# Reordering the second audio side of a two-batch cross-attention kernel: its sum of squares, its norms and its scratch buffer

## The chip, the cores and the metric

The kernel runs on all 8 cores of one Trainium2 chip. Every core computes two of the 16 batches, and no core talks to another. The metric is the device time in microseconds (us) of the slowest core. Each core has five engines with queues of their own, each worked off in order: TensorE (PE, with its weight loads shown as PEld), VectorE (DVE), ScalarE (ACT), GpSimd (POOL) and SyncE (SP, which only issues transfers here). They meet through semaphores.

## The reference

For each batch there are 512 rows of text `x` (512 wide) and 512 rows of audio `ctx` (384 wide).

```
text_p  = x   @ W_text  + b_text            # 512 x 512
audio_p = ctx @ W_audio + b_audio           # 512 x 512
Q = layer_norm(text_p,  g1, beta1)
K = layer_norm(audio_p, g2, beta2)
V = audio_p
alpha = softmax(Q @ K.T / sqrt(512))
y = (alpha @ V) @ W_out + b_out
out = layer_norm(y + x, g_out, beta_out)
```

Everything is float32.

## The kernel before

**Numbers.** A float32 product is made of three passes over operands that are cut into a high part (`_hi`, a rounded copy made by ACT, or by a converting transfer of POOL) and a rest (`_lo`, the difference, made by DVE): high by high, high by rest, rest by high. So every operand of PE has an ACT or DMA step and a DVE step in front of it. Each matmul is 128 by 128 by 512 columns.

**Layout.** Projections are computed transposed, one chunk `c` of 128 hidden features by 512 rows, four chunks to a side. A `Side` object holds the names of one side (`text` or `audio`): `raw[b][c]` the projection of batch `b`, `squares`, `hi`, `lo`, and `stats[b]`, a 128 by 512 buffer in which the inverse standard deviations of the rows stand. The weights are centred beforehand, so the projection has a mean of zero and a layer norm needs the sum of squares alone.

**One layer norm**, for a side and a batch: `add_bias` (L554 on ACT, L763 on DVE) takes the projection out of PSUM; `square` (L517, ACT) squares each chunk; `add_squares` (L779, DVE) adds the four chunks in three additions, each waiting for the one before it; then the sum over the 128 partitions, by a matmul with ones for text (`sum_text_squares`, L328, PE) and by an all-reduce for audio (`sum_audio_squares`, L1024, POOL); `inverse_deviation` (L525 Ln and L528 Exp, ACT) writes `stats`; `norm` (L785, DVE, four chunks) multiplies in place by gain and `stats`; `normed_hi` (L533, ACT) and `normed_lo` (L792, DVE) cut the result. For the second batch `add_bias` of text chunk `c` waits until `normed_lo` of the first batch's chunk `c` has read the buffer that it overwrites.

**PSUM** is 8 banks: `S` is the first four, `R` the others. `stats` of text is in `R[3]`, `stats` of audio in `S[3]` for both batches. The second text projection is made in `S`, and later the transposed probabilities of batch 0 are made in `S[0]` to `S[3]`. So the Ln of the second audio side waits until the text projection has left `S[3]` (`text.biased`, L524), and the transpose into `S[3]` waits until the second audio side is normed (L376).

**Attention of a batch.** `scores(b, t)` (PE, L253) for four tiles `t` of 128 rows; `score_max` (DVE: L798 the maximum, L800 the bias of the exponential); `exps` (ACT, L538, with its row sums read out by an accumulator instruction); `transpose_probs0(t)` (PE, L366) waits for `exps(0, t)`; `probs_hi` (ACT, L482) and `probs_lo` (DVE, L731); then products with the context (L399, L400, L403, L253) and with the output weights (L419, L474). Between the transposes of tile 2 and of tile 3 PE runs `sum_text_squares(1)`. `context_lo0(t)` (DVE, L731, 128 by 384) is the rest part of the context rows, which the products after the transposes need.

**Order.** It is written out by hand, one list of calls to an engine. In the stretch that the change touches (about 48 to 77 us), PE runs the second text projection, the scores of batch 0 and the transposes. DVE runs, in order: the additions of the first text side's squares, `context_lo0(0)` and `(1)`, the first text norms with their rests, `add_squares(audio, 1)`, the last `add_bias` of the second text side, and then the four `score_max(0, t)` with the second audio norms, additions and rests between them. ACT runs the first text side's high parts, the biases and squares of the second text side, and then the four `exps(0, t)`, with `inverse_deviation(audio, 1)` behind the first and `normed_hi(audio, 1, c)` behind the others. POOL issues the transfers that add the residual row (`add_residual(0)`, `(1)`, L1061, needed by `residual_sum1` on ACT, L573, and by the output rows), and then runs the all-reduce of the second audio side.

`res_parts` is a 128 by 512 buffer in SBUF that is free once its own all-reduce into `res_sum` is done (`s_ressum`).

Of the kernel before, what the change touches and what calls it, by code (L numbers as in the profile page):

```python
# [14 lines left out]
def cross_attention(nc, x_rows, x_cols, ctx_rows, ctx_cols, w_text, w_audio, w_audio_t, w_out, vectors, b_out,  # L15
# [13 lines left out]
    KH = H // P  # L29
# [16 lines left out]
    with ctx:  # L46
# [106 lines left out]
        class Side:  # L153


            def __init__(self, name, inT, in_hi, in_lo, w_hi, w_lo, chunks, raw, squares, hi, lo, bias, g, beta,
# [12 lines left out]
        text = Side("text", xT_in, xT_hi, xT_lo, wt_hi, wt_lo, KH, q_raw_of, q_squares, qT_hi_of, qT_lo_of, 0, G1,  # L169
                    BETA1, (R, S), (R[3], R[3]))  # L170
        audio = Side("audio", cT_in, cT_hi, cT_lo, wa_hi, wa_lo, KD, k_raw_of, k_squares, kT_hi_of, kT_lo_of, 1, G2,
                     BETA2, (S, R), (S[3], S[3]))

        s_smm, s_smax, s_sbias, s_exp, s_pinv = (
            sem("scores_product"), sem("scores_max"), sem("scores_bias"), sem("exp_made"), sem("p_inv_made"))
# [67 lines left out]
        def _(pe):  # L243
# [126 lines left out]
            def transpose_probs0(t):  # L370

                pe.wait_ge(s_exp, t + 1)
                for j in range(T):
                    if t == 0:
                        pe.wait_ge(text.biased, done(1, KH, j))
                    if t == 0 and j == 3:  # L376
                        pe.wait_ge(audio.normed, 2 * KH)
                    transpose_prob(t, j)

            def transpose_probs1():  # L380
# [99 lines left out]
        def _(act):  # L480
# [38 lines left out]
            def inverse_deviation(side, b):  # L519

                sums = audio.squares[:, 1, :] if side is audio else text.stats[b][:, :]
                act.wait_ge(side.summed, done(b, 1, 0))
                if b and side is audio:
                    act.wait_ge(text.biased, 2 * KH)  # L524
                nc.scalar.activation(side.stats[b][:, :], sums, ACT.Ln, scale=1.0 / H,  # L525
                                     bias=consts[:, EPSILON, 0:1]).then_inc(side.log_made, 1)
                act.wait_ge(side.log_made, done(b, 1, 0))
                nc.scalar.activation(side.stats[b][:, :], side.stats[b][:, :], ACT.Exp,  # L528
                                     scale=-0.5).then_inc(side.rstd_made, 1)

            def normed_hi(side, b, c):
                act.wait_ge(side.normed, done(b, KH, c))
                nc.scalar.activation(side.hi[b][c], side.raw[b][c], ACT.Identity,  # L533
                                     bias=cols[:, side.beta, c:c + 1]).then_inc(side.hi_made, 1)
# [135 lines left out]
            normed_hi(text, 0, 3)  # L670
            add_bias(text, 1, 1)
            add_bias(text, 1, 2)
            for c in range(KH):
                square(text, 1, c)
            exps(0, 0)
            inverse_deviation(audio, 1)
            exps(0, 1)
            normed_hi(audio, 1, 0)
            exps(0, 2)
            normed_hi(audio, 1, 1)  # L680
            normed_hi(audio, 1, 2)
            exps(0, 3)
            for j in range(T):
# [43 lines left out]
        def _(dve):  # L727
# [199 lines left out]
            add_squares(text, 0)  # L927
            normed_lo(audio, 0, 2)
            normed_lo(audio, 0, 3)
            context_lo0(0)  # L930
            context_lo0(1)
            for c in range(KD):
                norm(text, 0, c)
            normed_lo(text, 0, 0)
            norm(text, 0, 3)
            for c in range(1, KH):
                normed_lo(text, 0, c)
            add_squares(audio, 1)
            add_biases(text, 1, (3,))
            add_squares(text, 1, (1,))  # L940
            score_max(0, 0)
            context_lo0(2)
            context_lo0(3)
            add_squares(text, 1, (2,))
            score_max(0, 1)
            for c in range(2):
                norm(audio, 1, c)
            score_max(0, 2)
            for c in (2, 3):
                norm(audio, 1, c)  # L950
            add_squares(text, 1, (3,))
            normed_lo(audio, 1, 0)
            score_max(0, 3)
            normed_lo(audio, 1, 1)
            normed_lo(audio, 1, 2)
            inverse_sums(0)
            for j in range(T):
                probs_lo(0, j)
# [44 lines left out]
        def _(pool):  # L1003
# [74 lines left out]
            second_x_hi()  # L1078
            context_hi(0)
            finish_residual_row()  # L1080
            add_residual(0)
            add_residual(1)
            sum_audio_squares(1)
            context_hi(1)
            rest_context_rows1()
            scale_shift0(0)
# [56 lines left out]
```

## Time and profile before

| | us |
|---|---|
| median of 3 runs | 137.43 |
| lowest and highest run | 136.99 and 138.07 |
| profiled execution, its own time | 137.13 |
| its span, first to last instruction, slowest core | 134.8 |
| span of the other seven cores | 133.6 to 134.8 |
| PE busy | 127.3 (94%) |
| DVE busy | 91.4 (68%) |
| ACT busy | 82.1 (61%) |
| POOL busy | 35.0 (26%) |

The profile shows one execution on the slowest core. The profiled execution took 137.13 us, 2.3 us more than its span. Rows of a timeline give a start, a duration, the engine, the line and operation with output and inputs, the count of instructions put together in the row, and in brackets the idle time ahead of it and what ended it. On DVE and ACT an instruction may begin a little before the record of the one ahead of it ends; the step from one start to the next is what an instruction takes of its engine.

### The profile page before, as it was taken

To read this page: it belongs to the slowest core of one execution; us is meant where nothing else is said; L and a number is where in the kernel's file an instruction comes from. 1 tells how busy PE (TensorE), PEld (TensorE's weight loads), DVE (VectorE), ACT (ScalarE), POOL (GpSimd) and SP (SyncE) were. 2 spreads that over 40 slices of the span, in tenths; PEclk is the share of its full clock that TensorE was granted. 3 is DMA by queue.
4 is the path that set the end of the run, shared out by engine and by line. 5 is a ranking of instruction groups with operands and counts; after the bars stand their busy time and mean duration, and the time that the engine had idled before them with its cause. 6 is when DMAs were issued, how large, how long until landed. Compare 5 with 4: busy or idle time off the path is not lost.

```text
span 134.8 us, 1534 instructions; the slowest of 8 cores (133.6 to 134.8 us)
## 1 busy us (share of the span) xinstructions
PE 127.3 (94%) x509; PEld 106.1 (79%) x509; DVE 91.4 (68%) x154; ACT 82.1 (61%) x169; POOL 35.0 (26%) x35
## 2 busy tenths in 40 slices
PE   7899999999999999999999899999999999999930
PEld 7788888888888887888888588888888988888820
DVE  0538974989999368599999869657432583222781
ACT  3569718999996370796275777670674623733460
POOL 2001000089700070003600000100799000683430
PEclk9998888888888888888888888888888888888885
DMA  4999999998499929990000167080002200022224
GB/s 116 196 294 323 298 187 303 359 325 299 119 299 237 300 52 187 194 193 16 0 0 0 35 139 215 5 233 0 0 0 78 78 0 5 0 78 78 78 78 156
DMA packets 8118, 18.71 MB, mean 139 GB/s; under 512 B 944, under 2 KB 1712, under 8 KB 7728
## 3 DMA queue, kind: packets, MB, share of 16 engines
q1 hardware_dynamic: 6336, 13.52, 33.0%
q0 software_dynamic: 1632, 4.98, 17.5%
q10 hardware_dynamic: 144, 0.13, 0.3%
q8 instruction: 4, 0.07, 0.2%
q14 instruction: 2, 0.02, 0.0%
HBM read 14.43 MB, written 2.10 MB: 123 GB/s over the span
## 4 chain that ended last, share of the span: by engine, by line
PE 91%; DMA 3%; ACT 2%; DVE 1%; issue 0%; DVEq 0%; ACTq 0%
PE bank L253 37%; PE bank L279 14%; PE bank L419 12%; PE bank L298 9%; PE bank L345 7%; PE bank L366 3%; DMA k_raw<-in_w_audio 3%; PE bank L474 2%; PE bank L328 2%; PE bank L399 1%; PE bank L318 1%; PE bank L403 1%; PE bank L321 1%; PE bank L400 1%; PE bank L317 1%; ACT wa_hi L487 1%
## 5 line engine op out<-in xcount | busy, mean ns | idle before, releaser
L1024 POOL PARTITION_ALL_REDUCE k_squares<-k_squares x2 | 6.5, 3246 | 29.3 <-DVE k_squares L779 29.3
L538 ACT ACTIVATE probs<-bank,s_bias 128x512 f32<-128x512 f32 x8 | 5.5, 688 | 12.4 <-DVE s_bias L800 12.4
L731 DVE TENSOR_TENSOR cT_lo<-bank,cT_hi 128x512 fp32r<-128x512 f32 x6 | 4.2, 692 | 8.9 <-ACT cT_hi L482 8.9
L419 PE MATMUL bank<-wv_hi,cT_hi 128*128 128x512 f32 x21 | 9.2, 437 | 0.0
L419 PE MATMUL bank<-wv_lo,cT_hi 128*128 128x512 f32 x21 | 9.1, 433 | 0.0
L419 PE MATMUL bank<-wv_hi,cT_lo 128*128 128x512 f32 x21 | 9.1, 433 | 0.0
L798 DVE TENSOR_REDUCE s_max<-bank 128x1 f32<-128x512 f32 x8 | 5.5, 685 | 5.1 <-PE bank L253 5.1
L253 PE MATMUL bank<-pT_hi,c_hi 128*128 128x512 f32 x20 | 8.7, 433 | 0.0
L253 PE MATMUL bank<-pT_lo,c_hi 128*128 128x512 f32 x20 | 8.7, 433 | 0.0
L253 PE MATMUL bank<-pT_hi,c_lo 128*128 128x512 f32 x20 | 8.7, 433 | 0.0
L1067 POOL TENSOR_TENSOR y<-y,cT_in 128x512 f32<-128x512 f32 x4 | 5.1, 1281 | 11.4 <-ACT y L568 11.4
L533 ACT ACTIVATE qT_hi<-q_raw,cols 128x512 fp32r<-128x512 f32 x8 | 5.6, 722 | 3.0 <-DVE q_raw L785 3.0
L785 DVE SCALAR_TENSOR_TENSOR q_raw<-q_raw,cols,bank 128x512 f32<-128x512 f32 x8 | 5.6, 741 | 2.0 <-ACT bank L528 2.0
L253 PE MATMUL bank<-xT_hi,qT_hi 128*128 128x512 f32 x16 | 6.9, 433 | 0.0
L253 PE MATMUL bank<-kT_hi,qT_lo 128*128 128x512 f32 x16 | 6.9, 433 | 0.0
L253 PE MATMUL bank<-kT_lo,qT_hi 128*128 128x512 f32 x16 | 6.9, 433 | 0.0
L253 PE MATMUL bank<-xT_lo,qT_hi 128*128 128x512 f32 x16 | 6.9, 433 | 0.0
L253 PE MATMUL bank<-xT_hi,qT_lo 128*128 128x512 f32 x16 | 6.9, 433 | 0.0
L253 PE MATMUL bank<-kT_hi,qT_hi 128*128 128x512 f32 x16 | 6.9, 433 | 0.0
L1038 POOL DMA_DIRECT2D c_hi<-in_ctx_rows x2 | 1.2, 576 | 20.2 <-PE bank L253 20.2
L1029 POOL TENSOR_TENSOR c_lo<-c_in,c_hi 128x384 fp32r<-128x384 f32 x4 | 3.9, 1002 | 8.3 <-issue 8.3
L779 DVE TENSOR_TENSOR q_squares<-q_squares 128x512 f32<-128x512 f32 x6 | 5.7, 958 | 0.4 <-ACT q_squares L517 0.2
(168 smaller groups left out, 372.6 us busy)
## 6 DMA issues: line engine op xcount, KB each, us to landing
c_in<-in_ctx_rows SPq DMA_DIRECT2D x2, 768.0 KB, 8.7
c_hi<-in_ctx_rows POOLq DMA_DIRECT2D x2, 768.0 KB, 6.5
y<-in_w_out SPq DMA_DIRECT2D x4, 256.0 KB, 7.8
q_raw<-in_w_text SPq DMA_DIRECT2D x4, 256.0 KB, 11.5
xT_in<-in_x_cols SPq DMA_DIRECT2D x4, 256.0 KB, 11.5
probs<-in_x_cols SPq DMA_DIRECT2D x4, 256.0 KB, 12.7
y<-in_x_rows SPq DMA_DIRECT2D x1, 1024.0 KB, 9.6
pT_hi<-in_x_cols POOLq DMA_DIRECT2D x1, 1024.0 KB, 6.4
```

The costliest lines, as they stand in the source:

```text
L253: last = nc.tensor.matmul(psum, l, r, start=(k == 0 and n == 0), stop=(k == chunks - 1 and n == 2))
L279: last = nc.tensor.matmul(audio.banks[b][c][:, :], l, r, start=(k == 0 and n == 0), stop=(k == KD - 1 and n == 2))
L298: last = nc.tensor.matmul(R[c][:, :], l, r, start=(k == 0 and n == 0), stop=(k == KH - 1 and n == 2))
L345: last = nc.tensor.matmul(S[i][:, :], l, r, start=(k == 0 and n == 0), stop=(k == KH - 1 and n == 2))
L419: last = nc.tensor.matmul(R[t][:, :], l, r, start=(k == 0 and n == 0), stop=(k == KD - 1 and n == 2))
L533: nc.scalar.activation(side.hi[b][c], side.raw[b][c], ACT.Identity, bias=cols[:, side.beta, c:c + 1]).then_inc(side.hi_made, 1)
L538: nc.scalar.activation(probs[:, t, :], scores_bank[b][t][:, :], ACT.Exp, scale=SCALE, bias=s_bias[:, t:t + 1], accum_out=p_sum[:, t:t + 1] ...
L779: nc.vector.tensor_tensor(side.squares[:, 0, :], side.squares[:, 0, :], side.squares[:, c, :], ALU.add).then_inc(side.added, 1)
L785: nc.vector.scalar_tensor_tensor(out=side.raw[b][c], in0=side.raw[b][c], scalar=cols[:, side.g, c:c + 1], in1=side.stats[b][:, :], op0=ALU ...
L798: nc.vector.reduce_max(s_max[:, t:t + 1], scores_bank[b][t][:, :], AX.X).then_inc(s_smax, 1)
L1024: nc.gpsimd.partition_all_reduce(audio.squares[:, 1, :], audio.squares[:, 0, :], P, bass.bass_isa.ReduceOp.add).then_inc(audio.summed, 1)
L1067: nc.gpsimd.tensor_tensor(y0[:, t, :], y0[:, t, :], go_row, ALU.mult).then_inc(s_yg, 1)
```

## The change

- `stats` of the second audio side is `res_parts` (SBUF) in place of `S[3]` (PSUM). With it the transpose into `S[3]` loses its wait for the second audio norms, and the Ln waits for `s_ressum` in place of `text.biased`.
- DVE: `add_squares(audio, 1)` goes ahead of the first text norms, where `context_lo0(0)` and `(1)` stood. The four `norm(audio, 1, c)` go directly behind the first text rests, ahead of the last `add_bias` and of all maxima. The additions, rests and `context_lo0` between the maxima are dealt out anew.
- ACT: `inverse_deviation(audio, 1)` goes ahead of the second text side's squares; each `normed_hi(audio, 1, c)` for `c` of 0 to 2 stands directly behind `exps(0, c)`.
- POOL: `sum_audio_squares(1)` goes ahead of both `add_residual` transfers.

The number of instructions is the same on each engine; PE loses one wait.

```diff
         audio = Side("audio", cT_in, cT_hi, cT_lo, wa_hi, wa_lo, KD, k_raw_of, k_squares, kT_hi_of, kT_lo_of, 1, G2,
-                     BETA2, (S, R), (S[3], S[3]))
+                     BETA2, (S, R), (S[3], res_parts))
...
-                    if t == 0 and j == 3:
-                        pe.wait_ge(audio.normed, 2 * KH)
                     transpose_prob(t, j)
...
                 if b and side is audio:
-                    act.wait_ge(text.biased, 2 * KH)
+                    act.wait_ge(s_ressum, 1)
...
             add_bias(text, 1, 2)
+            inverse_deviation(audio, 1)
             for c in range(KH):
                 square(text, 1, c)
             exps(0, 0)
-            inverse_deviation(audio, 1)
+            normed_hi(audio, 1, 0)
             exps(0, 1)
-            normed_hi(audio, 1, 0)
+            normed_hi(audio, 1, 1)
             exps(0, 2)
-            normed_hi(audio, 1, 1)
             normed_hi(audio, 1, 2)
             exps(0, 3)
...
             normed_lo(audio, 0, 3)
-            context_lo0(0)
-            context_lo0(1)
+            add_squares(audio, 1)
             for c in range(KD):
                 norm(text, 0, c)
             normed_lo(text, 0, 0)
             norm(text, 0, 3)
             for c in range(1, KH):
                 normed_lo(text, 0, c)
-            add_squares(audio, 1)
+            for c in range(KH):
+                norm(audio, 1, c)
             add_biases(text, 1, (3,))
             add_squares(text, 1, (1,))
             score_max(0, 0)
+            add_squares(text, 1, (2, 3))
+            context_lo0(0)
+            score_max(0, 1)
+            normed_lo(audio, 1, 0)
+            normed_lo(audio, 1, 1)
+            context_lo0(1)
+            score_max(0, 2)
+            normed_lo(audio, 1, 2)
             context_lo0(2)
+            score_max(0, 3)
             context_lo0(3)
-            add_squares(text, 1, (2,))
-            score_max(0, 1)
-            for c in range(2):
-                norm(audio, 1, c)
-            score_max(0, 2)
-            for c in (2, 3):
-                norm(audio, 1, c)
-            add_squares(text, 1, (3,))
-            normed_lo(audio, 1, 0)
-            score_max(0, 3)
-            normed_lo(audio, 1, 1)
-            normed_lo(audio, 1, 2)
             inverse_sums(0)
...
             finish_residual_row()
+            sum_audio_squares(1)
             add_residual(0)
             add_residual(1)
-            sum_audio_squares(1)
             context_hi(1)
```

## Rows read from the trace of the kernel before

**Rows 1.** The page: busy time by engine, and PE's granted clock in 40 slices.

```profile
PE 127.3 (94%) x509; PEld 106.1 (79%) x509; DVE 91.4 (68%) x154; ACT 82.1 (61%) x169; POOL 35.0 (26%) x35
...
PEclk9998888888888888888888888888888888888885
```

**Rows 2.** The page: chain that ended last, share of the span by engine.

```profile
PE 91%; DMA 3%; ACT 2%; DVE 1%; issue 0%; DVEq 0%; ACTq 0%
```

**Rows 3.** Waits of PE, the last of three: us in total, times, longest.

```profile
PE bank L399 <- ACT pT_hi L482: 0.4, 1, 0.4
```

**Rows 4.** Timeline of PE and its weight loads, 74 to 76 us.

```profile
74.23 1.23 PE L328 MATMUL bank<-q_squares,ones 128*128 128x512 f32 x2
...
75.18 0.52 PEld L366 LDWEIGHTS bank<-ident,probs 128*128 128x128 f32 x4 [0.73 <-ACT probs L538]
75.28 0.70 PE L366 MATMUL bank<-ident,probs 128*128 128x128 f32 x4
```

**Rows 5.** Timeline of DVE, 52 to 63 us.

```profile
52.27 1.02 DVE L731 TENSOR_TENSOR c_lo<-c_in,c_hi 128x384 fp32r<-128x384 f32 x2
55.27 2.06 DVE L785 SCALAR_TENSOR_TENSOR q_raw<-q_raw,cols,bank 128x512 f32<-128x512 f32 x3 [1.98 <-ACT bank L528]
57.25 0.74 DVE L792 SCALAR_TENSOR_TENSOR qT_lo<-q_raw,cols,qT_hi 128x512 fp32r<-128x512 f32 x1
...
60.56 2.28 DVE L779 TENSOR_TENSOR k_squares<-k_squares 128x512 f32<-128x512 f32 x3
```

**Rows 6.** Timeline of POOL: the residual's issue, and both all-reduces of audio squares.

```profile
27.42 3.26 POOL L1024 PARTITION_ALL_REDUCE k_squares<-k_squares  x1 [15.42 <-DVE k_squares L779]
...
49.77 1.32 POOL L1061 DMA_DIRECT2D y<-res_sum  x1 [13.12 <-DMA res_sum<-in_b_out]
...
62.93 3.24 POOL L1024 PARTITION_ALL_REDUCE k_squares<-k_squares  x1 [10.54 <-DVE k_squares L779]
```

**Rows 7.** Timeline of DVE during these all-reduces.

```profile
27.98 0.75 DVE L763 TENSOR_SCALAR cT_in<-bank,bias_cols 128x512 f32<-128x512 f32 x1 [0.66 <-ACT cT_in L554]
...
63.41 2.31 DVE L779 TENSOR_TENSOR q_squares<-q_squares 128x512 f32<-128x512 f32 x1
```

**Rows 8.** Timeline of ACT, 60 to 75 us.

```profile
60.66 1.66 ACT L517 ACTIVATE q_squares<-q_raw 128x512 f32<-128x512 f32 x3
...
67.22 0.69 ACT L525 ACTIVATE bank<-k_squares,consts 128x512 f32<-128x512 f32 x1
67.94 0.58 ACT L528 ACTIVATE bank<-bank 128x512 f32<-128x512 f32 x1
68.89 0.69 ACT L538 ACTIVATE probs<-bank,s_bias 128x512 f32<-128x512 f32 x1 [0.37 <-DVE s_bias L800]
...
69.57 0.71 ACT L533 ACTIVATE xT_hi<-cT_in,cols 128x512 fp32r<-128x512 f32 x1
...
74.36 0.69 ACT L538 ACTIVATE probs<-bank,s_bias 128x512 f32<-128x512 f32 x1 [1.36 <-DVE s_bias L800]
```

**Rows 9.** Timeline of DVE, 66 to 70 us.

```profile
66.43 1.03 DVE L731 TENSOR_TENSOR c_lo<-c_in,c_hi 128x384 fp32r<-128x384 f32 x2
67.38 0.69 DVE L779 TENSOR_TENSOR q_squares<-q_squares 128x512 f32<-128x512 f32 x1
67.98 0.69 DVE L798 TENSOR_REDUCE s_max<-bank 128x1 f32<-128x512 f32 x1
68.70 0.15 DVE L800 TENSOR_SCALAR s_bias<-s_max 128x1 f32<-128x1 f32 x1
68.77 1.40 DVE L785 SCALAR_TENSOR_TENSOR cT_in<-cT_in,cols,bank 128x512 f32<-128x512 f32 x2
```

**Rows 10.** Timeline of ACT: the first reader of the residual sum.

```profile
86.61 0.62 ACT L573 ACTIVATE k_squares<-xT_in 128x512 f32<-128x512 f32 x1
```

**Rows 11.** Windows behind the last matmul: busy by engine, granted clock, DMA share, GB/s.

```profile
129.20:130.00 0.80, 0.00 (x0) 0.00 (x0) 0.76 (x2) 0.36 (x2) 0.19 (x1) 0.81 0.72 274
...
131.00:132.00 1.00, 0.00 (x0) 0.00 (x0) 0.83 (x2) 0.00 (x0) 0.00 (x0) 0.71 0.32 123
```

## The prediction, made before the change was run

> **What bounds the kernel now.** I read the page's busy shares first: PE works 94% of the span, at a granted clock that is 1.00 for the first slices and about 0.8 from then on [rows 1]. Then the chain of waits: 91% of the path that sets the end is PE's own work [rows 2]. Then PE's waits: only three, two of them at the very start and the last 0.4 us long, behind the first `pT_hi` [rows 3]. Nothing else holds PE. So a reordering of DVE, ACT and POOL can give almost nothing back: the 0.4 us at most. It can cost, wherever it makes an operand later than PE wants it. The question is thus which hand-over to PE has no room, and the timeline of PE and its weight loads answers it: the weight load of the fourth tile's transposes starts at 75.18, released by `exps(0, 3)` after 0.73 us of waiting, and the transposes follow at 75.28 [rows 4]. PE itself was covered by the sum of the text squares, two matmuls that start at 74.23 and whose record ends at 75.46, so PE passed from one to the other without a gap and the cover is used up, to 0.2 us at most. I take 0: any later `exps(0, 3)` delays PE one for one, and everything behind is PE work without gaps. I therefore replay the changed order up to that exponential, which now starts at 74.36 [rows 8].
>
> **The change, part by part.** I count a step from one start to the next.
>
> Steps, from the rows: context rest 0.48 (66.43 to 67.38 for two), addition 0.60, maximum 0.72 to its bias, which takes 0.15, the next instruction 0.07 behind the bias's start, and norm, rest and bias 0.66 each (1.40 for two of 0.74) [rows 9]. A chained pair of additions is 0.79 apart ((2.28 - 0.69) / 2) [rows 5, 9]. On ACT an exponential with its accumulator takes 0.68 (68.89 to 69.57), `normed_hi` 0.71, Ln to Exp 0.72, Exp 0.58 [rows 8]. From an end to a waiting engine's start I take 0.04 (the bias ends at 68.85, its exponential starts at 68.89) [rows 8, 9].
>
> *Additions ahead of the first text norms.* Three take 2.28 us: 52.27 to 54.55. The two context rests that leave took 1.02, and DVE then idled 1.98 until the first norm at 55.27 [rows 5]. So this fits with 0.7 us over and costs nothing; without the cover it would cost up to 1.3.
>
> *All-reduce.* POOL starts it at 54.6 instead of 62.93 and is done at about 57.9, long before ACT asks for it at 60.66. That also ends a loss: the addition that began at 63.41 took 2.31 instead of 0.69 while the all-reduce ran [rows 6, 7]. DVE gains 1.6 us there. What now runs beside the all-reduce are text norms, which read one operand from SBUF and one from PSUM; the nearest row, a PSUM read at 27.98 inside the first all-reduce, took its usual 0.75 [rows 7], so I take no delay; the upper bound is in the second rival. The first text rest, with two SBUF operands, starts at 57.25 [rows 5]. The blocked addition ended at 65.72, so its own 0.69 began at 65.03, 2.1 us into the all-reduce; shifted, that is 56.7, before 57.25: no delay.
>
> The Trainium skill (SBUF — State Buffer, section Who interferes with whom) says that a DVE instruction with two SBUF inputs contends with a GpSimd instruction that reads SBUF, and that the loser blocks for the whole instruction. By the letter the rest at 57.25 would stand until 57.9 and the sum below would be 0.6 larger; the row disagrees on the length, since the addition ended 0.45 us before the all-reduce's record did.
>
> *Residual transfers.* Both issues move behind the all-reduce, from 49.77 to about 57.9, 8 us later; their first reader starts at 86.61 [rows 6, 10]. Before, it stood 37 us behind the issue, now 29: nothing. POOL has nothing else queued behind them until the context of batch 1.
>
> *Inverse deviation early.* ACT reaches it at 60.66, where the squares began [rows 8]; the four text biases ahead of it wait for DVE's rests and stay where they are. Ln and Exp: 60.66 + 0.72 + 0.58 = 61.96. Writing to SBUF instead of PSUM I price between 0 and 0.1 more for both (the SBUF-to-SBUF rows are 0.71 for `normed_hi`, 0.69 for this Ln), and take 0. The wait on `s_ressum` is long met.
>
> *Norms of audio ahead of the maxima.* This is the expensive step. DVE comes free at 60.56 [rows 5] and now stands at the first `norm(audio, 1, 0)` until 62.00: 1.44 us idle, with the last text bias and all maxima queued behind it. Then 4 norms 2.64, bias 0.66, addition 0.60: 65.90. First maximum: bias of the exponential ends at 65.90 + 0.72 + 0.15 = 66.77, DVE free at 66.69. Two additions 0.79 + 0.60 and a context rest 0.48: 68.56. Second maximum: bias ends at 69.43, DVE free at 69.35; before, it ended at 68.85 [rows 9]. So at this point the change is 0.6 us late, although the squares were added early and the block is gone.
>
> *The new alternation.* From here each round is a closed loop: `exps(0, 1)` (0.04 + 0.68), then `normed_hi(audio, 1, 1)` (0.71), then on DVE the rest that waits for it (0.04 + 0.66), a context rest (0.48), the next maximum (0.72) and its bias (0.15): 3.48 us to a round. The bias of tile 2 ends at 69.43 + 3.48 = 72.91, that of tile 3, through `normed_hi(audio, 1, 2)`, at 76.39, and `exps(0, 3)` starts at 76.43. In the old order DVE had all the norms, additions and rests between the maxima free of such a wait, since the rest of chunk 1 and 2 stood behind the last maximum. DVE now idles about 0.9 and 1.5 us in the loops.
>
> *PE's removed wait.* The transpose into `S[3]` did not stand in PE's waits [rows 3]: nothing gained. The transposes of tile 2 will wait about 0.1 us for `exps(0, 2)`; this is swallowed by the larger wait behind it.
>
> **Sum.** 76.43 - 74.36 = 2.1 us of later `exps(0, 3)`, with no room at PE, and nothing behind it that could return it. The profiled execution took 137.13, so 139.2; its time lies 0.3 below the median, from which it would be 139.5. I say 139.4. Errors in the steps (some 25 of them, 0.02 each) and the spread of the runs before (136.99 to 138.07) give this case 138.8 to 140.1.
>
> **Rivals.**
>
> *PE's clock gives the pause back (not slower).* Place: behind the pause of 2 us that PE gets before the fourth tile's transposes. The clock was 1.00 in the first slices and then about 0.8 [rows 1]; if the pause set it back to 1.00, a quarter more columns would pass, 0.19 us returned in each us. Two thirds returned (1.4 us) is the deciding point, 7 us at 1.00; then 137.4 to 138.3. Against it: when PE rested behind the last matmul, the clock stayed at 0.81 and then fell [rows 11]. 5%.
>
> *Text norms blocked by the all-reduce.* If one operand from SBUF is enough to be blocked, the norm of 55.27 starts at 56.7, 1.5 us late (if the block outlasts what the old addition showed, the first rest alone stands, 0.6). All that follows on DVE and ACT shifts with it: 140.0 to 139.4 + 1.5 = 140.9. PE's first scores still have their operands: the first rest would end at 59.5, scores start at about 60. For it: the 2.31 of the addition; against it: the 0.75 of the PSUM read [rows 7]. 8%.
>
> *The pause lowers the clock.* PE has nothing from 129.2 on; the clock is 0.81 until 130 and 0.71 on average in 131 to 132 [rows 11], so it falls to its lower level (1.2 GHz, 0.50) some 2 to 2.5 us behind the last matmul; the new pause is 2.0 us. At 0.50 each us of the old work costs 0.6 us more; how long it would last no row shows, and I take 1 to 3 us: 140 to 141.3. 6%.
>
> The Trainium skill (TensorE: Matmul & The Clock Gate, section Part 1: The HAM clock gate) states that idleness of the PE halves its clock until it has been busy again; the tail agrees that rest halves it.
>
> *The replay is too long.* If ACT and DVE hand over sooner than I count, or the old exponential had unseen room at PE, the stall is about 1 us: 138.4, within 1% or just above. 11%.
>
> The forecast keeps 70%.
>
> **Range and chances.** 138.4 takes in the short-replay case's centre, 140.9 the blocked norms; outside lie the clock rising, some of the clock falling and half of the short replay, under 20%. One per cent, 1.4 us, is about what a measurement can tell from no change; 138.8 is that line. Slower: the forecast, the blocked norms, the fallen clock and a little of the short replay, 0.84. Within 1%: most of the short replay, and most of the clock that rises, 0.13. Faster by over 1% would need a mechanism that takes PE's own work away, and only the clock could: 0.03.
>
> **What the changed profile would show.** The all-reduce at about 54.6, DVE's text norms at 0.74 still; DVE idle about 1.4 us ahead of the audio norms at 62; L792 of chunk 1 and 2 waiting for ACT's L533; `exps(0, 3)` at about 76.4; a wait of PE (or its weight load) of about 2 us for L538 ahead of the fourth transposes. Wrong would be an exponential at 76.4 with PE not waiting, a DVE that is not idle at 60.6, or a clock other than 0.81 behind the pause.

## The result, and the profile after

The changed kernel took **140.86 us** (median of 4 runs, 140.42 to 141.47) against 137.53 (4 runs, 136.99 to 138.07) for the kernel before beside it: a ratio of **1.0246, 95% interval 1.0189 to 1.0302**, 3.3 us slower. That it is slower is clear of the noise; whether by more than 2% the interval leaves open. A ratio with an interval, here and below, leaves out runs in which half of the chip's cores lag at a lower granted clock, so it need not be the quotient of the two medians beside it. The prediction was 139.4, slower. The direction and the place were right; the loss is two thirds larger than the 2.0 forecast. Its profiled execution took 140.42 us with a span of 138.2 on core 2.

The page of the changed kernel (busy time, granted clock in 40 slices, the chain by engine), its waits of PE, and the cores:

```profile
PE 129.4 (94%) x509; PEld 106.7 (77%) x509; DVE 90.0 (65%) x154; ACT 81.7 (59%) x169; POOL 34.7 (25%) x35
...
PEclk9999888888888888888888668888888888888886
...
PE 70%; ACT 10%; DVE 8%; DMA 5%; issue 3%; SPq 1%; DVEq 0%; ACTq 0%
...
PE bank L366 <- ACT probs L536: 1.7, 1, 1.7
...
core 0: 136.2 us, clock 0.826
core 1: 137.8 us, clock 0.818
core 2: 138.2 us, clock 0.817
core 3: 138.1 us, clock 0.817
core 4: 136.4 us, clock 0.823
core 5: 136.7 us, clock 0.822
core 6: 137.1 us, clock 0.820
core 7: 137.0 us, clock 0.822
```

Against [rows 1 to 3] three things are new. PE has a wait of 1.7 us for the exponential in front of the fourth transposes. The chain is no longer 91% PE: it runs back from that wait through ACT and DVE. And PE is 2.1 us *busier* with the same 509 matmuls, and two digits of its clock are 6 among 8s. The cores fall into two groups: 0 and 4 to 7 end at 136.2 to 137.1, 1 to 3 at 137.8 to 138.2. Before, all eight lay within 133.6 and 134.8.

**The replay came out.** DVE after, in the stretch of [rows 5, 9] (start, duration, instruction, idle ahead of it):

```profile
52.61 2.28 DVE L777 TENSOR_TENSOR k_squares<-k_squares 128x512 f32<-128x512 f32 x3
55.62 2.06 DVE L783 SCALAR_TENSOR_TENSOR q_raw<-q_raw,cols,bank 128x512 f32<-128x512 f32 x3 [0.73 <-ACT bank L526]
57.60 0.75 DVE L790 SCALAR_TENSOR_TENSOR qT_lo<-q_raw,cols,qT_hi 128x512 fp32r<-128x512 f32 x1
...
62.42 2.08 DVE L783 SCALAR_TENSOR_TENSOR cT_in<-cT_in,cols,res_parts 128x512 f32<-128x512 f32 x3 [1.42 <-ACT res_parts L526]
...
71.34 0.75 DVE L790 SCALAR_TENSOR_TENSOR xT_lo<-cT_in,cols,xT_hi 128x512 fp32r<-128x512 f32 x1 [0.80 <-ACT xT_hi L531]
...
74.81 0.75 DVE L790 SCALAR_TENSOR_TENSOR xT_lo<-cT_in,cols,xT_hi 128x512 fp32r<-128x512 f32 x1 [1.46 <-ACT xT_hi L531]
```

and ACT's exponentials, for [rows 8]:

```profile
69.92 0.69 ACT L536 ACTIVATE probs<-bank,s_bias 128x512 f32<-128x512 f32 x1 [1.28 <-DVE s_bias L798]
...
73.39 0.69 ACT L536 ACTIVATE probs<-bank,s_bias 128x512 f32<-128x512 f32 x1 [2.08 <-DVE s_bias L798]
...
76.85 0.69 ACT L536 ACTIVATE probs<-bank,s_bias 128x512 f32<-128x512 f32 x1 [2.08 <-DVE s_bias L798]
```

This core reaches the stretch 0.35 us later than the one before (55.62 for 55.27), and everything is read against that. DVE idles 1.42 us ahead of the audio norms, then 0.80 and 1.46 in the two loops; the exponentials are 3.47 and 3.46 apart; the last one starts at 76.85, which is 76.85 - 74.36 - 0.35 = 2.14 us late.

**What came on top.** PE after, around the fourth transposes, and then two-microsecond windows of the same core (busy by engine with counts, then the granted clock):

```profile
77.69 0.82 PE L366 MATMUL bank<-ident,probs 128*128 128x128 f32 x4 [1.66 <-ACT probs L536]
78.82 0.77 PE L397 MATMUL bank<-pT_hi,c_hi 128*128 128x512 f32 x1 [0.32 <-ACT pT_hi L480]
79.38 0.63 PE L398 MATMUL bank<-pT_hi,c_lo 128*128 128x512 f32 x1
...
82.08 1.22 PE L401 MATMUL bank<-pT_lo,c_hi 128*128 128x512 f32 x4
```

```profile
76.00:78.00 2.00, 0.34 (x4) 0.32 (x3) 1.45 (x5) 0.78 (x2) 0.00 (x0) 0.81 0.35 35
78.00:80.00 2.00, 1.68 (x7) 1.18 (x6) 1.29 (x3) 1.92 (x4) 0.00 (x0) 0.53 1.10 81
80.00:82.00 2.00, 2.00 (x7) 1.58 (x6) 1.85 (x3) 1.88 (x4) 0.00 (x0) 0.56 0.84 241
82.00:84.00 2.00, 2.00 (x9) 1.64 (x9) 0.03 (x1) 0.60 (x1) 0.00 (x0) 0.81 0.82 284
```

The same windows on core 0 of that execution:

```profile
78.00:80.00 2.00, 2.00 (x8) 1.67 (x9) 2.00 (x4) 2.00 (x5) 0.00 (x0) 0.81 0.88 181
```

The kernel before, PE behind its fourth transposes:

```profile
76.36 0.52 PE L399 MATMUL bank<-pT_hi,c_hi 128*128 128x512 f32 x1 [0.39 <-ACT pT_hi L482]
...
78.55 0.70 PE L403 MATMUL bank<-pT_lo,c_hi 128*128 128x512 f32 x2
```

The transposes start 77.69 - 75.28 = 2.41 us later, 2.06 without the offset: the forecast's stall. Then the eight matmuls up to the first L401 take 82.08 - 78.82 = 3.26 us where they took 78.55 - 76.36 = 2.19. The granted clock was about 0.50, the lower of the two levels (1.2 GHz), from 78.2 to 81.6, on cores 1, 2 and 3 alone. All eight cores waited the same 1.7 us for the exponential, so the wait by itself does not decide which core falls; why these three fell is open. The five cores that kept 0.81 have a median span of 136.7, 2.15 over the 134.55 before: the forecast. The three that fell have 138.1, 1.4 more, and the metric takes the slowest core.

### The profile page after: what moved, and what is told of

Read it like the earlier page. It is cut to its first block, busy times and chain, and to the rows that moved or that the text cites. A ratio compares the mean times of both kernels' runs of the same rounds, so it can differ in the third digit from the quotient of the medians.

```text
span 138.2 us, 1533 instructions; the slowest of 8 cores (136.2 to 138.2 us)
## 1 busy us (share of the span) xinstructions
PE 129.4 (94%) x509; PEld 106.7 (77%) x509; DVE 90.0 (65%) x154; ACT 81.7 (59%) x169; POOL 34.7 (25%) x35
## 4 chain that ended last, share of the span: by engine, by line
PE 70%; ACT 10%; DVE 8%; DMA 5%; issue 3%; SPq 1%; DVEq 0%; ACTq 0%
PE bank L253 23%; PE bank L417 12%; PE bank L279 9%; PE bank L298 9%; PE bank L345 7%; DMA k_raw<-in_w_audio 5%; ACT qT_hi L531 2%; PE bank L366 2%; DVE s_max L796 2%; PE bank L472 2%; ACT probs L536 2%; PE bank L397 1%; DVE c_lo L729 1%; PE bank L398 1%; DVE cT_in L783 1%
## 5 line engine op out<-in xcount | busy, mean ns | idle before, releaser
L366 PEld LDWEIGHTS bank<-ident,probs 128*128 128x128 f32 x32 | 4.2, 156 | 3.2 <-ACT probs L536 2.9
L366 PE MATMUL bank<-ident,probs 128*128 128x128 f32 x32 | 5.0, 310 | 1.7 <-ACT probs L536 1.7
```

Of the source, the lines that this page charges most:

```text
L366: last = nc.tensor.transpose(S[j][:, t * P:(t + 1) * P], probs[:, t, j * P:(j + 1) * P], ident[:, :])
```

## The experiments

**Reading them.** "Whole runs" are medians of the times of all runs, against the kernel before, which was run beside each group. These runs were on four chips, where many cores are granted a clock near 1.00 in an execution and some stay at 0.82 throughout or drop to it on the way, so medians of whole runs mix clocks. I therefore compare spans of single cores at the same mean clock, over all executions: "near 1.00" is a mean of 0.95 or more, "at 0.82" is 0.81 to 0.83. The kernel before: 186 cores near 1.00, median 122.1; 20 cores at 0.82, 134.1 to 135.2; the other 194 of its 400 cores lie between, at 0.91 to 0.92. Ratios are given only where the comparison gave an interval.

My theory: **the closed loop** of maximum, exponential, `normed_hi` and rest makes `exps(0, 3)` late; PE rests; and **the rest lowers the clock** on some cores. Rivals: the loss comes from the buffer of the deviations in SBUF; from the early sum and POOL's new order; from the wait for the audio norms ahead of the last bias and the maxima.

### The changed kernel again (a2_after, a3_after, f2_after)

No edit: the yardstick on these chips.

> The changed kernel as it is, beside the others of this group. Theory: the fourth exponential of batch 0 comes late through the alternation, PE rests, and some cores fall to 0.50 behind the rest, all others not. At a granted clock of 0.81: 2.0 to 2.1 us later on the cores that keep their clock, 3.4 on those that fall, ratio 1.02 to 1.03. At a clock near 1.00, PE reaches the transposes some 6 us earlier and rests ahead of the third transposes as well: 3 to 5 us later than before. Rival (the difference between the kernels was that of the single comparison): under 1.5 us.

> The changed kernel once more, as the measure of the others of this group: at 0.81, 3.3 us slower than before, with some cores at 0.50 behind PE's rest and others not; at a clock near 1.00, 3 to 5 us slower on undisturbed cores. Rival (the bare delay of 1.9 us costs clearly less than the change): then a second cause is in the change.

> The changed kernel itself, as the measure of this group. Theory: at 0.81, 3.3 us slower than before on the slowest core, 2 us slower on cores that keep their clock; at a clock near 1.00, 4 us slower on cores at the same clock. Rival: the loss of the first comparison does not come back.

Whole runs: 130.39 against 131.26 before (ratio 0.9924, 0.9870 to 0.9978), 130.27 against 131.45, 133.99 against 137.14. By the metric, the slowest core, the changed kernel is thus not slower on these chips, because 194 of 400 cores of the kernel before lie between the two clocks, and only 9 of 200 of the changed kernel. On like cores it is slower: 181 cores near 1.00, median 126.6, 4.5 over before; ten at 0.82 at 136.4 to 138.4. Of those ten, four lie at 136.4 to 136.7 and six at 137.5 to 138.4: the two groups of the first comparison again. Near 1.00 PE's matmuls are shorter and the vector work is not, so PE is early at two hand-overs (waits of the slowest core in its profile, us in total, times, longest):

```profile
PE bank L366 <- ACT probs L536: 3.5, 2, 2.8
```

### The loop cut (e1_rests_behind, e1_again)

The changed kernel with the rests of chunks 1 and 2 behind the last maximum, where the kernel before had them.

```diff
             normed_lo(audio, 1, 0)
-            normed_lo(audio, 1, 1)
             context_lo0(1)
             score_max(0, 2)
-            normed_lo(audio, 1, 2)
             context_lo0(2)
             score_max(0, 3)
+            normed_lo(audio, 1, 1)
+            normed_lo(audio, 1, 2)
             context_lo0(3)
```

> The changed kernel, with the two rests that wait inside the alternation (second audio side, chunks 1 and 2) moved behind the last maximum. Theory (the closed loop of exponential, high part, rest and maximum makes the fourth exponential 2.1 us late, and the pause that PE gets from it brings the lower clock): the fourth exponential starts at about 73.8, bounded by the scores, PE has no pause ahead of the fourth transposes, the clock stays at 0.81 on all cores, 137.5. Rival 1 (the 1.4 us in which DVE stands ahead of the audio norms is enough by itself): the exponential is about 0.6 to 1.4 late, 138.1 to 139. Rival 2 (another part costs: the scratch buffer in SBUF, the early all-reduce, the later residual transfers): stays near 140.9.

> The changed kernel with the rests of chunks 1 and 2 behind the last maximum, as in the first group, beside the changed kernel itself. Theory (the closed loop makes the lateness): at 0.81 no pause ahead of the fourth transposes and the time of before, 2 to 2.5% under the changed kernel; at a clock near 1.00 the fourth exponential 3.7 us earlier than in the changed kernel, time 3 to 4 us under it. Rival (the audio norms ahead of the maxima are the whole cause): under 1 us below the changed kernel.

Whole runs: 125.08 against 130.94, and 127.21 against 131.26 (ratio 0.9589, 0.9488 to 0.9691). The 66 cores near 1.00 have a median of 121.4: 5.2 under the changed kernel and 0.7 under the kernel before. ACT of the cut kernel, and then of the kernel of the next experiment, which keeps the loops (their all-reduces start at 51.45 and 51.53, so the times compare directly):

```profile
67.72 0.69 ACT L536 ACTIVATE probs<-bank,s_bias 128x512 f32<-128x512 f32 x1 [0.53 <-DVE s_bias L798]
...
69.01 0.68 ACT L536 ACTIVATE probs<-bank,s_bias 128x512 f32<-128x512 f32 x1
```

```profile
69.34 0.69 ACT L538 ACTIVATE probs<-bank,s_bias 128x512 f32<-128x512 f32 x1 [2.08 <-DVE s_bias L800]
...
72.81 0.69 ACT L538 ACTIVATE probs<-bank,s_bias 128x512 f32<-128x512 f32 x1 [2.08 <-DVE s_bias L800]
```

With the loop 3.47 us to a round, as on the chip of the first comparison; without it 1.29, and the last exponential is 72.81 - 69.01 - 0.08 = 3.7 us earlier. Near 1.00 two moved lines undo the whole loss, with the buffer, the early sum and the early norms all kept: the loop is the main cause there. What is left of the change is 0.7 better than the kernel before, but 1.0 worse than the early sum alone (120.4, below). A wait of PE is of that size: in the profile each of the eight cores of the cut kernel still waits 1.3 us for an exponential, each of the early sum alone 0.2 to 0.3.

```profile
PE bank L366 <- ACT probs L536: 1.3, 1, 1.3
```

Both kernels have the early sum, and the buffer costs nothing (below); what differs is the order behind the early sum, the audio norms ahead of the maxima above all. No run has these alone. At 0.82 the cut kernel has four cores: 134.8 and 135.0, level with the kernel before, and 136.8 and 136.9, which is not. So the cut decides nothing at the clock at which the loss was found.

### PE kept busy in the rest (e2_busy_pause, f1_busy_pause, e5_busy_both)

The changed kernel with extra matmuls into a free bank, whose result nobody reads. The first two are one kernel, run twice; the third also fills the rest ahead of the third tile's transposes.

```diff
             sum_text_squares(1)
+            for _ in range(5):
+                nc.tensor.matmul(R[0][:, :], kT_hi[:, 1, 0:P], kT_hi[:, 0, :], start=True, stop=True)
             transpose_probs0(T - 1)
```

```diff
-            for t in range(T - 1):
+            for t in range(T - 2):
                 transpose_probs0(t)
+            for _ in range(6):
+                nc.tensor.matmul(R[0][:, :], kT_hi[:, 1, 0:P], kT_hi[:, 0, :], start=True, stop=True)
+            transpose_probs0(T - 2)
             sum_text_squares(1)
+            nc.tensor.matmul(R[0][:, :], kT_hi[:, 1, 0:P], kT_hi[:, 0, :], start=True, stop=True)
             transpose_probs0(T - 1)
```

> The changed kernel, with five extra matmuls of 512 columns (no part of the result) on PE between the sum of the text squares and the fourth transposes: they fill 1.3 us of the pause. Theory (2.1 us are the late exponential, the rest is the clock that falls on some cores because PE rests): the exponential stays at about 76.8, no core falls to 0.5, 139.6. Rival 1 (the clock falls for another reason, as for the transposes or the second short wait): some cores still fall, 140.9. Rival 2 (the lower clock is no part of the price, all 3.4 us are late work): 140.9 with no core at 0.5.

> The changed kernel with five extra matmuls (no part of the result) between the sum of the text squares and the fourth transposes, beside the changed kernel. Theory: at a granted clock of 0.81 the pause of 1.66 us is filled but for 0.35, no core falls to 0.50, and the time is before plus 2.0 to 2.2, 1.0 to 1.4 under the changed kernel. At a clock near 1.00 the rest ahead of the third transposes (2.8 us) is not filled and the cores fall there: within 1 us of the changed kernel. Rival (the fall has nothing to do with the rest): as the changed kernel at either clock.

> The changed kernel, with six extra matmuls of 512 columns ahead of the third transposes and one ahead of the fourth (none is part of the result): at 0.81 they fill PE's pause of 1.66 us but for some 0.2 us and end before the exponential is made. Theory (the lower clock follows PE's rest): no core falls to 0.50 at these transposes; at 0.81 the time is before plus 2.1 and 1 to 1.4 us less than the changed kernel's; at a clock near 1.00 two pauses of about 2 us stay, and some cores still fall, with at most 1 us between the two. Rival (the clock falls with the transposes or for another reason): cores fall as in the changed kernel, same time.

Near 1.00 the first did not decide: 125.4 (32 cores) and 125.7 (28) against 126.6. Of its profiled cores eight of eight still fell in one execution and six of eight in the other (of the unfilled kernel 22 of 24), and the rest ahead of the third transposes was left open:

```profile
70.18 1.12 PE L366 MATMUL bank<-ident,probs 128*128 128x128 f32 x4 [2.81 <-ACT probs L538]
```

The third kernel, with both filled, has 126.0 (72 cores), and four of its eight profiled cores still fell; rests of 1.4 and 1.7 us remained ahead of the third and fourth transposes. Its whole runs: 134.49 against 131.26 (ratio 0.9890, 0.9836 to 0.9944). So near 1.00 the filler did not show the clock's share.

At 0.82, the clock at which the loss was found, it did, as far as spans tell: 136.3, 136.6, 136.8 and 136.8 for the first filler, 136.9, 137.0, 137.0 and 137.0 for the second. Eight of eight cores lie 1.6 to 2.3 us over the middle of the cores before (134.7), in the group of the cores that kept their clock; of the unfilled kernel six of ten, and 19 of 32 cores in the four runs of the first comparison, lie 1.3 or so higher. **Filling the rest takes away the upper group and leaves about 2 us, the stall.** The eight cores come from four executions, none of them profiled, so that none of them fell to 0.50 is read from the spans and not seen.

### The delay by itself (d2_delay, d3_delay, d3_filled)

The kernel before, with two or three copies into a scratch buffer on ACT ahead of `exps(0, 3)` (1.2 and 1.9 us); the third with six extra matmuls ahead of the fourth transposes besides.

```diff
                 act.wait_ge(s_sbias, done(b, T, t))
+                for n in range(3 if (b, t) == (0, T - 1) else 0):
+                    if n:
+                        act.wait_ge(s_scratch, n)
+                    nc.scalar.activation(scratch[:, 0, :], f(wt_hi[:, 0, :]), ACT.Copy).then_inc(s_scratch, 1)
```

> The kernel before, with two extra ACT copies (into a scratch buffer, no part of the result) between the wait and the exponential of the fourth tile of batch 0: nothing of the change, only a fourth exponential that is 1.2 us later. Theory (PE pays a late exponential one for one, and a longer rest brings the lower clock on some cores): at a clock of 0.81 PE rests about 0.8 us, no core falls, 1.2 us slower than before; at a clock near 1.00 the rest is longer already and some cores may fall, 1.2 to 3 us slower on undisturbed cores. Rival (the exponential has room at PE): no change.

> The kernel before, with three such copies: the fourth exponential is 1.9 us later, nearly what the change does, by ACT alone. Theory: at 0.81 PE rests about 1.6 us ahead of the fourth transposes as in the changed kernel; cores that keep their clock are 1.9 us slower, those that fall to 0.50 3 us or more, the slowest of eight 3 to 3.4 us. At a clock near 1.00: cores fall too, 2 to 4 us slower on undisturbed cores. Rival (the second part of the loss belongs to something else in the change): 1.9 us and no core at 0.50.

> The same delay of 1.9 us, with six extra matmuls of 512 columns (no part of the result) on PE ahead of the fourth transposes: 1.58 us at 0.81, 1.28 at 1.00. Theory (the fall follows the rest): at 0.81 no core falls and the time is before plus 1.9 to 2.0, 1 to 1.4 under the kernel with the bare delay; at a clock near 1.00 fewer cores fall and undisturbed cores are up to 1.4 us under the bare delay. Rival (the fall has nothing to do with the rest): as the bare delay.

Near 1.00: 124.1 (28 cores, 2.0 over before) for a delay of 1.2, 125.2 (32 cores, 3.1 over) for 1.9, and 124.7 (34 cores) with the same 1.9 filled. Whole runs: 129.2, 128.35 (0.9786, 0.9694 to 0.9878) and 132.7 against 131.45. Near 1.00 a late exponential thus costs its own length and about 0.8 to 1.2 on top. Windows of core 7, first with the delay alone, then filled:

```profile
68.00:70.00 2.00, 0.00 (x0) 0.00 (x0) 1.16 (x2) 1.94 (x4) 0.00 (x0) 1.00 0.00 0
70.00:72.00 2.00, 1.31 (x5) 0.94 (x6) 0.49 (x2) 1.44 (x4) 0.00 (x0) 0.65 0.67 205
72.00:74.00 2.00, 2.00 (x5) 1.59 (x6) 2.00 (x4) 2.00 (x5) 0.00 (x0) 0.50 1.02 234
```

```profile
70.00:72.00 2.00, 0.78 (x5) 0.58 (x6) 0.42 (x2) 1.58 (x5) 0.00 (x0) 1.00 0.69 155
72.00:74.00 2.00, 2.00 (x9) 1.45 (x10) 2.00 (x4) 2.00 (x5) 0.00 (x0) 1.00 1.10 268
```

In the same two microseconds, 72 to 74, PE gets five matmuls through at 0.50 and nine at 1.00. Of the eight profiled cores seven fell with either delay and three when it was filled; none did in the cut kernel (two executions), in the two with the early sum below, nor with the buffer alone. The filler returned 0.5 us in the median, so most of what the delay costs on top is not accounted for; it left 1.2 us of PE's wait for the exponential open.

### The buffer in SBUF alone (f3_sbuf_stats)

The kernel before with the deviations in `res_parts` and PE's wait removed; no order changed.

```diff
-                     BETA2, (S, R), (S[3], S[3]))
+                     BETA2, (S, R), (S[3], res_parts))
...
-                    if t == 0 and j == 3:
-                        pe.wait_ge(audio.normed, 2 * KH)
...
-                    act.wait_ge(text.biased, 2 * KH)
+                    act.wait_ge(s_ressum, 1)
```

> The kernel before with nothing but the scratch buffer moved: inverse deviations of the second audio side in SBUF, the wait of the transpose gone, the wait of the Ln replaced; the order is the old one on every engine. Theory (the buffer is no part of the loss): at 0.81 the wait of the transpose did not bind, so the same time as before; at a clock near 1.00, where that wait held PE for 1.8 us in the delayed kernels, PE goes on sooner but then waits longer for the fourth exponential: at most 0.5 us either way on cores at the same clock. Rival (Ln and Exp into SBUF or norms that read two SBUF operands cost time): slower by 0.5 us or more.

136.88 against 137.14; ten cores near 1.00 at 122.1 and six at 0.82 at 134.0 to 135.2, both as before. That rival is out. Near 1.00 the removed wait is not empty: the kernel with the delay of 1.9, which still has it, shows the first line, the buffer kernel the other two (waits of PE; cores 2 and 5):

```profile
PE bank L368 <- DVE k_last L791: 1.8, 1, 1.8
```

```profile
PE bank L366 <- ACT probs L536: 1.8, 2, 1.1
...
PE bank L328 <- DVE q_squares L777: 0.9, 2, 0.5
```

Where the delayed kernel waits 1.8 us for the norms, the buffer kernel waits for the exponentials and the squares instead, which DVE's unchanged order makes late; its spans show nothing gained.

### The last bias first (e3_bias_first)

The changed kernel with the last text bias ahead of the audio norms, so that DVE does it in its idle time.

```diff
+            add_biases(text, 1, (3,))
             for c in range(KH):
                 norm(audio, 1, c)
-            add_biases(text, 1, (3,))
```

> The changed kernel, with the last text bias ahead of the four audio norms, so that it is done while DVE would stand: everything behind comes 0.66 us earlier, the alternation stays. Theory: the fourth exponential starts at about 76.1 (in the time of the changed profile), PE's pause is about 1.0 us instead of 1.66; the late work costs 1.4 us, 138.9 if the shorter pause leaves the clock at 0.81 on all cores, 140.3 if the slowest core still falls. Rival (the idle time of DVE is of no account, the alternation is paced by something else): 140.9.

131.54 against 130.94; 42 cores near 1.00 at 125.8, 0.8 under the changed kernel, which is one bias (0.66) and a little; two at 0.82 at 135.4 and 137.1. The idle time ahead of the norms is one part of the stall, and a small one.

### The early sum alone, and a split sum (e4_early_sum, e6_split)

The kernel before with the three additions and the all-reduce early, and nothing else of the change.

```diff
-            context_lo0(0)
-            context_lo0(1)
+            add_squares(audio, 1)
             for c in range(KD):
                 norm(text, 0, c)
...
-            add_squares(audio, 1)
+            context_lo0(0)
+            context_lo0(1)
             add_biases(text, 1, (3,))
...
+            sum_audio_squares(1)
             add_residual(0)
             add_residual(1)
-            sum_audio_squares(1)
```

The second kernel adds to that a sum of text squares in two halves of 256 columns, one on either side of the fourth transposes, to cover PE's wait for `pT_hi` [rows 3].

```diff
-            sum_text_squares(1)
+            sum_text_squares1_half(LEFT)
             transpose_probs0(T - 1)
+            sum_text_squares1_half(RIGHT)
```

> The kernel before, with only the early additions of the second audio side's squares (the two context rests take their old place) and the all-reduce ahead of the residual transfers. Theory (this part is covered by DVE's idle time and by the residual's 29 us of room): the all-reduce starts at about 54.6, the addition that took 2.31 takes 0.69, no gain and no loss at PE, 137.5. Rival (the all-reduce blocks the first text norms, or the residual comes late): text norms of more than 0.74 or a new wait of PE, 138.5 or more.

> The kernel before with the early additions and the early all-reduce, and the sum of the second text squares cut in two halves of 256 columns, one ahead of the fourth transposes and one behind them. Theory (the early sum frees DVE of the 2.31 us addition, so the fourth exponential is ready 0.6 us earlier, and the second half covers the first wait for the transposed probabilities): PE's 0.4 us wait goes, 0.4 to 0.5 us under before at 0.81; at a clock near 1.00 DVE is nearer to the bound and the early sum alone gave 2 us or more, so 2 to 3 us under before. Rival (PE's own work is all that counts): same as before.

Whole runs: 123.37 against 130.94, and 124.2 against 131.26 (ratio 0.9471, 0.9385 to 0.9557). On like cores near 1.00: 120.4 (30 cores) and 120.2 (50), 1.7 and 1.9 under before; the theory of the early sum, no gain, missed there. At 0.82: 134.5 and 134.6, and 134.1 to 135.9, about as before. The whole-run ratio is thus mostly clock: 194 cores of the kernel before have a mean clock of about 0.917 (127 to 130.7 us), those of these two do not. What such a mean is made of shows in the buffer kernel, which has the old order: core 2 is at 1.00 up to 74 us and at 0.81 from 76 on.

```profile
72.00:74.00 2.00, 2.00 (x11) 1.61 (x10) 1.41 (x3) 1.97 (x4) 0.00 (x0) 1.00 0.93 166
...
76.00:78.00 2.00, 2.00 (x10) 1.65 (x9) 2.00 (x5) 1.94 (x4) 0.00 (x0) 0.81 0.65 208
```

Why the kernels with the early sum are mostly spared that drop is open. PE's waits of the early sum and of the split one:

```profile
PE bank L399 <- ACT pT_hi L482: 0.5, 1, 0.5
...
PE bank L366 <- ACT probs L538: 0.2, 1, 0.2
```

```profile
PE bank L375 <- ACT probs L548: 0.7, 1, 0.7
```

The split takes the wait for `pT_hi` away and lengthens the one for the exponential by as much: the half that went behind the transposes had been their cover. Its expected gain at 0.82 is a miss. So the early sum is the useful part of this change, and with it alone the kernel beats both kernels near 1.00 and is level with the one before at 0.82.

## Why the prediction was right in direction and wrong in size

- **Additions, all-reduce, residual transfers: as forecast.** 52.61, 54.99 and 58.10 for 52.27, 54.6 and 57.9, with the core's 0.35. Text norms unblocked: 2.06 for three, in [rows 5] 2.06. The first text rest, at 57.60 and so 2.61 us into the all-reduce, took 0.75: no delay, as forecast. (ACT has three text biases ahead of the deviations, not four; the fourth is DVE's. Nothing hangs on it.)
- **Deviations into SBUF.** Taken as 0 within 0 to 0.1; Ln 0.71 and Exp 0.63 for 0.69 and 0.58 [rows 8], so 0.07.
- **Norms ahead of the maxima.** Idle time 1.42 for 1.44; the bias of tile 1 ends at 69.88 for 69.43 + 0.35.
- **The loops.** 3.47 and 3.46 us a round for 3.48; `exps(0, 3)` 2.14 late for 2.1; PE's transposes 2.06 late. The loop cut on chip undid it, so this is shown near 1.00 and not only replayed; at 0.82 it rests on the replay and on the profile after.
- **PE's removed wait: nothing gained**, shown by the buffer alone at both clocks.
- **"Nothing behind it that could return it": true, but something behind it took more.** The failed step is the sum's term for PE's clock behind the pause: the sum carries 0.81 through and puts that term at nothing. On three of eight cores the clock fell to 0.50 there, which cost 1.07 us in the eight matmuls of core 2 and 1.3 to 1.4 in the spans. Added to the forecast's 139.2 this gives 140.3 to 140.6; the profiled execution took 140.42. A clock other than 0.81 behind the pause was also one of the prediction's own signs of being wrong.
- The fall stood among the rivals ("The pause lowers the clock", 140 to 141.3) with 6%. Its price was right, though the length that went into it was a guess without a row. Its chance was not: I set a 2.0 us pause beside a fall 2 to 2.5 us behind the last matmul [rows 11] and treated it as one event that happens or not. It is an event of each core: 3 of 8 cores had it in the profiled execution, 19 of 32 in the four runs by their spans (137.5 to 139.3; the other 13 have 135.7 to 137.1), and at least one in every run. Even at 3 in 8 for a core, eight cores independent of one another would all be spared in 2% of runs (0.625 to the eighth power, an estimate); the metric takes the slowest.
- The forecast's own case ends at 140.1, and the median of 140.86 lies above it. The paragraph on the range goes up to 140.9, for the sake of "Text norms blocked by the all-reduce", which did not happen; that the median lies just under that is luck.
- The rival "PE's clock gives the pause back" fell: the clock went down, not up. "The replay is too long" fell too: the transposes came 2.06 us late, not 1.

That the rest brings the fall is shown near 1.00 by the delay alone: with it seven of eight profiled cores fell, three of eight when the rest was filled in part, and none in the profiles of the kernels that add no such rest (the cut, the early sum, the split, the buffer alone; the kernel before has no profile near 1.00). At 0.82 it is seen in the first comparison's windows, and the filled kernels support it by their spans (eight of eight cores in the lower group, against four of ten unfilled). The Trainium skill (TensorE: Matmul & The Clock Gate, Part 1: The HAM clock gate) says that an idle PE drops to 1.2 GHz, half its full clock; the windows here agree, 0.81 or 1.00 before the rest and 0.50 behind it.

## What to carry to other kernels

When work is moved ahead of a hand-over, replay the new order as loops between engines: an instruction of DVE that waits for ACT, placed ahead of the next thing that ACT waits for, ties the two into a round that no spare capacity shortens. A new rest of PE costs its length and possibly a lower clock behind it, and that has to be weighed for the slowest of all cores, not for one. Of a change in several parts, run each alone: here, near 1.00, the early sum gained 1.7 us, the buffer did nothing, two lines in the loops lost 5.2, and some 1.0 is left with the norms and what moved with them, which were not run alone.

## What the runs showed of the hardware

**The block by the all-reduce ends before its record.** In the cut kernel the first text rest, with two SBUF operands, starts inside the all-reduce (DVE, then POOL):

```profile
51.26 2.06 DVE L783 SCALAR_TENSOR_TENSOR q_raw<-q_raw,cols,bank 128x512 f32<-128x512 f32 x3
53.24 0.99 DVE L790 SCALAR_TENSOR_TENSOR qT_lo<-q_raw,cols,qT_hi 128x512 fp32r<-128x512 f32 x1
```

```profile
51.45 3.24 POOL L1019 PARTITION_ALL_REDUCE k_squares<-k_squares  x1 [16.78 <-DVE k_squares L777]
```

It takes 0.99 instead of 0.74; its own 0.74 began at 53.24 + 0.25 = 53.49, 2.04 us into an all-reduce of 3.24. The prediction read 2.1 out of [rows 7]. POOL's next instruction starts at 54.55, 3.10 us behind the all-reduce's start, so the record's length is about right. The Trainium skill (SBUF — State Buffer, SBUF: two separate sides) says that whichever starts first gets the shared pair of ports for the whole instruction, and that the other fully blocks; who is blocked agrees, how long does not. The text norms of the first row, with one SBUF and one PSUM operand, took their usual 2.06 for three.

**The granted clock differs from chip to chip and from core to core.** Every core of the first comparison whose clock is on record had 0.81 to 0.83 on average, most of those of the experiments more, and in one run of the kernel before cores 0 and 1 had 0.918 and 0.917, 2 and 3 0.820 and 0.818, and the others 0.988 to 0.997. A core of that kernel takes 134.7 us at 0.82 and 122.1 near 1.00. The same change costs a like core 2.1 at the one if its clock holds, 3.5 if it falls, and 4.5 at the other, where 22 of 24 profiled cores fell. Part of that is that PE comes earlier to the same vector work: matmuls follow each other 0.23 us apart near 1.00 and 0.26 at 0.81, and a round of the loop takes 3.47 us at both.
